# Moving transposed attention probabilities into band matrices: engine copies or DMAs

### What does this kernel compute?

```python
def local_attention(q, k, v):            # b, 16 heads, n tokens, 64 features; windows of w = 32
    bq = q.reshape(b, h, nw, w, d)
    # look(): each window sees the window before it and itself, 64 keys
    bk2, bv2 = (look(bk), look(bv))
    mask = (it < jb) | (it > jb + w) | (jb == -1)
    sim = jnp.einsum('bhwie,bhwje->bhwij', bq, bk2) * QK_SCALE
    attn = jax.nn.softmax(jnp.where(mask, -big, sim), -1)
    return jnp.einsum('bhwij,bhwje->bhwie', attn, bv2)

for i in range(DEPTH):                   # DEPTH = 6, x is [b, n, 128]
    x = attn_layer(shift_tokens(x), ...) + x
    x = ffn_layer(shift_tokens(x), ...) + x
...
x = x + 0.5 * stack(_layernorm(x))
x = x + attention(_layernorm(x))
x = x + 0.5 * stack(_layernorm(x))
```

### What was edited?

SyncE gets a function `place` that issues one DMA for each block move that ScalarE and VectorE did, with one semaphore `placed` that counts 16 for each DMA. It stands at the head of each slot in SyncE's program, before the copy of past keys and the weight loads of that slot. TensorE and the transposes wait on the new counts. Nothing else moves. ScalarE's `place` (the same moves as ACT.Copy) and VectorE's `place_own` (the own block of window 0), each called once a slot, are gone.

```diff
+def placements(m):
+    used = min(WPT, WINS[m])
+    return used + has_past(m) + (TL[m] > 1) + used - 1
+
+def placed_until(v):
+    return 16 * sum(placements(w // GROUPS) for w in range(v + 1))
...
+            def place(v):
+                m = v // GROUPS
+                sp.wait_ge(transposed, v + 1)
+                need(sp, valued, v)
+                for q in range(min(WPT, WINS[m])):
+                    rows, nj = slice(WIN * q, WIN * (q + 1)), with_window(m, q)
+                    sp.dma_start(band[rows, 0:nj, :, WIN * q:WIN * (q + 1)], probs_t[rows, 0:nj, :, 1, :]).then_inc(placed, 16)
+                if has_past(m):
+                    q = WIN * ((WINS[m - 1] - 1) % WPT)
+                    sp.dma_start(band_past[q:q + WIN, :, :], probs_t[0:WIN, 0, :, 0, :]).then_inc(placed, 16)
+                if TL[m] > 1:
+                    sp.dma_start(band[P - WIN:P, 0, :, P:SPAN], probs_t[0:WIN, 1, :, 0, :]).then_inc(placed, 16)
+                for q in range(1, min(WPT, WINS[m])):
+                    rows, nj = slice(WIN * q, WIN * (q + 1)), with_window(m, q)
+                    sp.dma_start(band[WIN * (q - 1):WIN * q, 0:nj, :, WIN * q:WIN * (q + 1)],
+                                 probs_t[rows, 0:nj, :, 0, :]).then_inc(placed, 16)
+
             def body(n, prev, cur):
+                k = n // 2
                 if not cur:
+                    for g in range(2):
+                        place(GROUPS * n + g - 2)
                     return
-                k = n // 2
                 for g in range(GROUPS):
+                    if prev or g >= 2:
+                        place(GROUPS * n + g - 2)
                     if has_past(n):
                         keep_past_keys(GROUPS * n + g)
...
-                        pe.wait_ge(placed, v + 1)
-                        pe.wait_ge(placed_too, v + 1)
+                        pe.wait_ge(placed, placed_until(v))
...
-                    def place(v, own_from=0):
...
-                            place(u - 2, own_from=PLACED_TOO)
...
-                        need(dve, placed, w)
-                        need(dve, placed_too, w)
+                        need(dve, placed, placed_until(w - 1))
...
-                    def place_own(w):
...
-                            place_own(u - 2)     
```

More of the change, by code:

```diff
@@ L53 @@
 FIRST_MASK, NEXT_MASK = range(2)
-PLACED_TOO = 1
 KEYS_TOO = 2
@@ L256, in macaron @@
         rows_summed, sums_inverted, normed = sem("rows_summed"), sem("sums_inverted"), sem("normed")
-        transposed, placed, placed_too = sem("transposed"), sem("placed"), sem("placed_too")
+        transposed, placed = sem("transposed"), sem("placed")
         valued, o_saved, v_proj, v_saved = sem("valued"), sem("o_saved"), sem("v_proj"), sem("v_saved")
@@ L371, in body @@
                     sp.dma_start(rotary[:], rot2).then_inc(rot_in, 16)
+            sp.wait_ge(cleared, CLEARED)
             emit(body, 0)
@@ L857, in body @@
                             guess_lengths()
-                        if prev:
-                            place(u - 2, own_from=PLACED_TOO)
                         if cur:
@@ L907, in body @@
                             gates()
-                        if cur:
-                            place(u - 2, own_from=PLACED_TOO)
                         if next_step:
```

### What did one profiled run look like?

One profiled execution on the slowest core, in us unless ns is written; L12 is line 12 of the kernel. 1 busy time (PEld: TensorE's weight loads), 2 busy tenths in 40 slices (PEclk: granted clock), 3 DMA queues, 4 the chain that ended last, 5 costly groups with the idle time before them and its releaser, 6 DMA issues.

```text
span 1342.6 us, 29618 instructions; the slowest of 8 cores (1326.0 to 1342.6 us)
## 1 busy us (share of the span) xinstructions
PE 1137.4 (85%) x11042; PEld 828.8 (62%) x11042; DVE 965.3 (72%) x2122; ACT 845.6 (63%) x1912; POOL 497.2 (37%) x463
## 2 busy tenths in 40 slices
PE   3788988988989888898866689989888989899896
PEld 2566666666666665665643557667666666666674
DVE  2887887797787789788614585686876776876861
ACT  2566685685775876767622475586676576766763
POOL 5443343344343435344300342343442343433320
PEclk9798998898998999999868786787978887988886
DMA  7100210110120021021100110110110110200000
GB/s 224 45 22 2 56 41 1 52 45 1 46 48 4 2 71 26 2 56 42 63 0 1 52 45 1 52 45 2 56 41 2 56 42 1 75 23 5 13 2 6
DMA packets 65469, 46.04 MB, mean 34 GB/s; under 512 B 52016, under 2 KB 53808, under 8 KB 65072
## 3 DMA queue, kind: packets, MB, share of 16 engines
q1 hardware_dynamic: 65328, 44.15, 12.4%
HBM read 37.67 MB, written 0.18 MB: 28 GB/s over the span
## 4 chain that ended last, share of the span: by engine, by line
PE 50%; DVE 21%; ACT 17%; issue 9%; DMA 1%; DVEq 0%; SPq 0%; POOL 0%; ACTq 0%
PE psum L486 11%; PE psum L391 5%; PE psum L503 4%; PE psum L571 4%; DVE q_terms L1039 4%; PE psum L481 4%; PE psum L453 4%; PE psum L456 3%; PE psum L454 3%; ACT band L769 3%; ACT band L777 3%; PE psum L601 3%; DVE newton L944 3%; PE psum L401 3%; ACT khat L791 2%
## 5 line engine op out<-in xcount | busy, mean ns | idle before, releaser
L486 PE MATMUL psum<-band,V 128*64 128x128 f32 (+2 forms) x1344 | 198.6, 326 | 26.8 <-ACT band L777 20.3
L1305 POOL TENSOR_TENSOR probs<-probs,inv_sum 128x512 f32<-128x512 f32 (+1 forms) x96 | 89.8, 935 | 301.2 <-DVE inv_sum L1009 301.2
L503 PE MATMUL psum<-khat,q_rotated 128*32 128x256 f32 x2608 | 181.0, 411 | 0.0
L1312 POOL TENSOR_TENSOR k_rotated<-k_terms 128x512 f32<-128x512 f32 (+2 forms) x96 | 107.0, 1114 | 184.8 <-DVE k_terms L1039 184.3
L791 ACT ACTIVATE khat<-k_normed 32x512 f32<-32x512 f32 (+2 forms) x192 | 107.8, 562 | 93.3 <-DVE k_normed L1052 91.0
L1318 POOL TENSOR_TENSOR q_rotated<-q_terms 128x512 f32<-128x512 f32 (+2 forms) x96 | 107.2, 1117 | 147.5 <-DVE q_terms L1039 147.5
L486 PEld LDWEIGHTS psum<-band,V 128*64 128x64 f32 x1344 | 127.1, 152 | 46.8 <-ACT band L777 24.5
L391 PE MATMUL psum<-inv_rows,row_sel 128*128 128x64 f32 (+1 forms) x768 | 106.5, 283 | 58.4 <-DVE inv_rows L947 58.4
L391 PEld LDWEIGHTS psum<-inv_rows,row_sel 128*128 128x128 f32 x768 | 97.3, 197 | 92.2 <-DVE inv_rows L947 88.1
L1299 POOL TENSOR_TENSOR probs<-probs,inv_q 128x512 f32<-128x512 f32 (+1 forms) x96 | 94.4, 984 | 141.0 <-DVE probs L1030 141.0
L1039 DVE SCALAR_TENSOR_TENSOR k_terms<-psum,vecs,rotary 128x512 f32<-128x512 f32 (+2 forms) x192 | 118.3, 658 | 36.3 <-ACT squares L797 36.1
(11 more groups left out here) (128 smaller groups left out, 2270.1 us busy)
## 6 DMA issues: line engine op xcount, KB each, us to landing
wqk<-w_qk_dram SPq DMA_DIRECT2D x48, 256.0 KB, 5.0
wv<-w_v_dram SPq DMA_DIRECT2D x12, 512.0 KB, 6.0
wo<-w_o_dram SPq DMA_DIRECT2D x12, 512.0 KB, 4.2
khat<-khat SPq DMA_DIRECT2D x48, 128.0 KB, 2.4
rotary<-rot_dram SPq DMA_DIRECT2D x2, 2048.0 KB, 11.6
w<-w_dram SPq DMA_DIRECT2D x12, 341.0 KB, 4.6
w<-w_dram SPq DMA_DIRECT2D x12, 192.0 KB, 3.0
V<-mask_dram SPq DMA_DIRECT2D x1, 768.0 KB, 6.8
```

The costliest lines, as they stand in the source:

```text
L486: last = mm(p_heads[rows_out, pair, P * j:P * j + wide], V[:, m % 3, j, feat:feat + DH], band[:, j, h, 0:wide], start=(j == 0 and not has_ ...
L503: last = mm(bank[WIN * q:WIN * (q + 1), j * width:(j + 1) * width], qr[:, ab, WIN * w:WIN * (w + 1)], khat[:, gv, ab, :, WIN * w:WIN * (w ...
L1312: tt(k_rotated[:, :, 0:t], k_terms[:, 0::2, 0:t], k_terms[:, 1::2, 0:t], ALU.add).then_inc(k_rot, 1)
```

### What were the times without the change?

| | before |
|---|---|
| time | 1346.66 us (median of 2 runs, 1344.04 to 1349.29) |
| profiled execution | 1344.41 us, span of its slowest core 1342.6 us |
| PE busy | 1137.4 us (85%) |
| DVE busy | 965.3 us (72%) |
| ACT busy | 845.6 us (63%) |
| POOL busy | 497.2 us (37%) |
| TensorE clock granted, mean | 0.869 |
| DMA | 65469 packets, 46.04 MB |
| chain that ended last | PE 50%, DVE 21%, ACT 17%, issue 9% |

### Did it help?

Change in run time: +23.9%.

| | before | after |
|---|---|---|
| time, median | 1344.48 us (10 runs) | 1665.47 us (11 runs, 1658.26 to 1677.0) |
| ratio | | 1.2389, 95% interval 1.2356 to 1.2421: slower |
| span of the slowest core | 1342.6 us | 1658.2 us |
| PE busy | 1137.4 us | 1242.3 us |
| PE not busy (span less busy) | 205.2 us | 415.9 us |

The span grew by 315.6 us: TensorE stands idle 210.7 us more, and the same matmuls are busy 104.9 us more. The first comes from waits, the second from a lower granted clock.

A forecast was written before the change was run, and what follows sets the result against it. The prediction took the relay from transpose to TensorE as the path in third slots: 5 to 6 us added a step, less 2 us from freed engines, 3.3 us over 24 steps, 1347 + 79 = 1426; predicted 1425 us, range 1350 to 1530.

The forecast's parts named there:

- The direction and the place: Whole kernel: slower by over 2% at chance 0.74; the relay VectorE, ScalarE, TensorE is the path in each step's third slot.
- The price of an issue: SyncE's queue, up to nine transfers a unit after the transpose: estimated at 0.45 us each.
- The landing: End of the relay, before TensorE starts: the last transfer was estimated to take 2 us to land.
- two slots of each step: TensorE starts some 2.9 us later in the third slot and 1.4 us later in the heads of the unit before it.
- the past keys: Second chunk of a layer: their copies queue behind the placements, so place_keys waits about 2 us in some slots.
- The gain that was booked: Every step: the freed engines give back 2 us, against some 5 to 6 us of added delay.
- The amount freed: ScalarE's copies into the bands: some 2.9 us a unit removed, over 96 units, much of it off the path.
- The way to the other side: Issues at 0.33 us, third-slot wait up under 2 us, every slot half a microsecond shorter: near 1325 us; over 2% faster, 0.12.

### Why was the prediction wrong?

**The main cause.** The kernel became 24% slower because nine DMAs issued one behind the other, and the landing of the last, now stand between VectorE's transpose and TensorE's product with V, and nearly every slot is bound there (a step has four slots, and a slot places the blocks of one unit, four heads of a chunk). The relay, from the end of the transpose to TensorE's first product with V, grew from 3.1 to 7.5 us in the third slot; TensorE's idle time before those products grew from 54.9 to 259.7 us, and it waited for the bands 94 times in 96 units, where it had waited for the copies 48 times. With four or five of the transfers issued from ScalarE's queue instead, and the same transfers otherwise, the kernel took 1460.5 us, 205 less than 1665.47. With all copies left on the engines and one single transfer put behind them, it took 1573.44 us, 226 more than the kernel before, run beside it (1347.06). The two do not add up to the 321 us lost; how much is issue and how much landing in each slot stays open. A third of the longer span, 104.9 of 315.6 us, is not waiting but the same matmuls at the lower clock that follows the waits.

**The direction and the place were right.** The prediction said slower, and that the path runs from the transpose through the placement to TensorE, most of all in the third slot. The runs bear this out. It gave 1425 us with a range up to 1530, and 1665 lies far outside.

**The price of an issue was too low.** It was taken as 0.45 us, between a load of long rows that issued in 0.33 and a copy with short rows that issued in 0.60. The transfers have short rows of 128 bytes, and they measured 0.61 us, or 0.65 with the gap to the next. Nine are 5.8 us, not 4. The landing was right: 1.8 to 1.9 us against 2. So the relay of the third slot grew by 4.3 us and not by 2.9. The 0.33 was no price for issues that follow each other: the same load took 0.66 us in the changed kernel, where another issue stands right in front of it, and another load, two issues behind it in the kernel before, took 0.65.

**Too few slots were counted.** The prediction charged two slots of each step and the past keys, 5 to 6 us a step. TensorE's added idle time is 210.7 us over 24 steps, 8.8 us a step. In the trace of the changed kernel TensorE waits for the bands 0.37, 1.05, 4.79, 1.58, none, 2.46, 4.41 and 1.59 us in eight successive units (the third slots are those of 4.79 and 4.41), so slots that had been counted as having slack wait too. The single `probs_t` and `band` are not the way by which a late unit delays the next: the transposes waited 1.6 us in all for a placement, and the placements were released by the transpose in 91 cases. The chain of one slot runs instead from the late products with V (their end at 526.26) through the matmuls that TensorE has behind them in its program, then VectorE's rotary products `k_terms` (531.53) and `q_terms` (533.13), to the next transpose (534.44). That this way carries most of the delay in other slots too was not tested.

With 0.65 us an issue the prediction's own two slots would have come to 4.3 and 2.9 us (for 2.9 and 1.4), with some 1 us of past keys about 8 us a step: an estimate of 197 us over 24 steps. That is close to the 210.7 us of added idle time, but it would be so partly by luck: the slot ahead of the third waited only 1.05 and 2.46 us in the two steps read, and slots that were not counted, with up to 1.59 us, make up for it.

**The gain that was booked was not there.** 2 us a step, 48 us in all, were credited to the freed engines. With the old copies run again by ScalarE into a spare tile the changed kernel took 1665.1 us, the same time. Once the relay got longer, ScalarE was no longer on the path, and its freed 250 us became waiting time. The amount freed was also put too high, at 2.9 us of ScalarE a unit: its busy time fell by 252.7 us, 2.6 a unit.

**The clock was left out.** The same matmuls were busy 1242.3 us against 1137.4, at a mean granted clock of 0.793 against 0.869. In one step TensorE was busy 2.5 of 9 us, and the 12 us behind ran at 0.50 of full clock, 1.2 GHz. With nine unused products in 24 of the waits, short enough to end before the data came, the kernel took 1596.1 us, 69 less, at a mean clock of 0.850, and its own matmuls were busy 71.9 us less. So at least a fifth of the loss is the clock's; the fill covers only one wait in each step, and what the clock costs in the others was not measured. The Trainium skill, page "TensorE: Matmul & The Clock Gate", section on the clock gate, says that activity releases the throttle and that the idle state is the slow one; this trace agrees with its 0.50 stretch behind the wait.

**The past keys were a minor term.** The copies within `khat` that keep the last window's keys queue behind the placements; their delay was priced at about 2 us in some slots, inside the 5 to 6. With their copies issued ahead of the placements the kernel took 1625.38 us: 40 us, or 3.3 for each of the 12 steps that have them, an eighth of the loss. The waits themselves were longer than 2 us (VectorE's 174.0 us were 48 waits, 3.6 each), but most of them lay off the path.

**The way to the other side** (issues at 0.33 us and half a microsecond of relief a slot) failed in both its conditions. Its own terms would not have given its 1325 us either: under 2 us more in 24 third slots, against half a microsecond in each of 96 slots, nearly cancel.

### What carries over to other kernels?

Before short copies are moved from an engine to a DMA queue, count the transfers between producer and consumer, multiply by the issue time of a similar transfer that stands right behind another in the trace, and add one landing; here nine times 0.65 and 1.9 us, 7.8 by this sum and 7.5 measured (the landing counts from the start of its issue), stood against 3.1 us of engine copies. Relief of an engine is worth nothing where the longer relay takes it off the path. A wait of TensorE is paid twice where the granted clock falls behind it, so look at the clock of the stretch after the wait, not only at the wait.

### What did the runs show of the hardware that was not expected?

- The issue time on SyncE's queue hardly depends on the size: 0.52 us for 16 KB in rows of 512 bytes, 0.60 for 16 KB and 0.61 for 32 KB in rows of 128 bytes, 0.60 to 0.65 for 128 KB. What stands in front matters too, it seems: the same load of `wo` issued in 0.33 us in the kernel before, and in 0.66 in the changed kernel, right behind another issue. The cause is not shown.
- ScalarE's queue issues at 0.60 to 0.64 us as well, in parallel with SyncE's; in the slot read, one of its issues took 0.89 us, and the last landing 2.39 in place of 1.91.
- With 173,000 more packets the transfers still landed after 1.8 to 1.9 us, as the single transfer in long rows did (1.8), and the DMA engines' share rose only from 12.4% to 17.9%.
- More work made the kernel faster: 101 us of unused matmuls took 69 us off the time, by the clock. One transfer of 16 KB in every unit cost 226 us, of which 102.5 of the 230.6 in the profiled span were slower matmuls.
- A float32 product of 256 columns shows in the trace as two matmuls, 32 for 16 written ones, 0.22 us each in a stretch at a granted clock of 1.00.
